# Full-height operands for the partial products of an adaLN/FFN/recurrent kernel, and a new place and count for its unread products

**Profiler page.** How to read it: one execution, slowest core, us unless ns; L and a number is a source line. 1 busy time by engine, 2 the same in 40 slices (tenths; PEclk the granted TensorE clock), 3 DMA queues, 4 the chain that set the end, 5 groups by cost and what they waited for, 6 DMA issues and landing times.

```text
span 1688.9 us, 100732 instructions
## 1 busy us (share of the span) xinstructions
PE 1615.6 (96%) x41341; PEld 1350.9 (80%) x41341; DVE 1328.6 (79%) x8590; ACT 1149.6 (68%) x7851; POOL 11.5 (1%) x12
## 2 busy tenths in 40 slices
PE   2699999999999999999999999999999999999998
PEld 1477788888878888888888888888888888888786
DVE  8688887878878787887878788787878878787674
ACT  1267776776767677676767767676776767667674
POOL 2000000000000000000000000000000000000000
PEclk7799899999999999999999999999999999999998
DMA  5000000000000000000000000000000000000000
GB/s 206 7 4 10 4 4 10 4 13 4 14 4 4 14 4 13 4 13 4 4 13 4 13 4 14 4 4 13 4 14 4 13 4 4 10 7 4 7 4 8
DMA packets 9581, 21.01 MB, mean 12 GB/s; under 512 B 1536, under 2 KB 7712, under 8 KB 8864
## 3 DMA queue, kind: packets, MB, share of 16 engines
q1 hardware_dynamic: 9120, 14.58, 2.5%
HBM read 12.48 MB, written 2.10 MB: 9 GB/s over the span
## 4 chain that ended last, share of the span: by engine, by line
PE 88%; DVE 5%; ACT 5%; issue 1%; DMA 0%; SPq 0%; DVEq 0%
PE gates L355 57%; PE mm_b L497 4%; PE mm_a L311 3%; PE mm_b L330 3%; PE turn_b L436 3%; PE turn_b L497 3%; ACT fold L678 3%; PE mm_b L426 3%; PE mm_a L426 3%; PE mm_a L344 2%; PE mm_b L311 2%; DVE state L919 1%; ACT pace L683 1%; PE mm_a L279 1%; PE mm_b L344 1%
## 5 line engine op out<-in xcount | busy, mean ns | idle before, releaser
L355 PEld LDWEIGHTS gates<-state,wr_h 128*128 128x128 f16 x36864 | 1027.6, 96 | 224.2 <-DVE state L919 200.0
L355 PE MATMUL gates<-state,wr_h 128*128 128x24 f16 x36864 | 1118.8, 178 | 21.4 <-DVE state L919 7.1
L678 ACT ACTIVATE fold<-gates 128x6 f32<-128x6 f32 x2048 | 364.6, 178 | 455.4 <-PE gates L355 432.9
L938 DVE TENSOR_TENSOR_SCAN cells<-fold 128x10 f32<-128x10 f32 x2048 | 364.6, 179 | 231.2 <-ACT fold L678 186.7
L919 DVE SCALAR_TENSOR_TENSOR state<-pace 128x2 f16<-128x2 f32 x2048 | 340.8, 167 | 89.0 <-ACT pace L686 3.1
L686 ACT ACTIVATE pace<-cells 128x2 f32<-128x2 f32 x2048 | 396.0, 205 | 0.2
L683 ACT ACTIVATE pace<-gates 128x2 f32<-128x2 f32 x2048 | 337.3, 165 | 0.0
L927 DVE TENSOR_TENSOR_SCAN state<-pace,state 128x5 f16<-128x5 f32 x2048 | 303.7, 169 | 0.0
L716 ACT ACTIVATE hist<-state 128x8 f16<-128x8 f16 x1024 | 226.2, 221 | 0.3 <-DVE state L927 0.3
L953 DVE COPY fold<-cells 128x4 f32<-128x4 f32 x1024 | 165.0, 161 | 0.0
L436 PE MATMUL turn_b<-w_h,hid_h 128*128 128x256 f16 x768 | 126.1, 276 | 0.8 <-DVE hid_h L988 0.8
(11 more groups left out here) (161 smaller groups left out, 1142.8 us busy)
## 6 DMA issues: line engine op xcount, KB each, us to landing
w_s<-in_w SPq DMA_DIRECT2D x2, 2048.0 KB, 14.6
xt_s<-in_xt SPq DMA_DIRECT2D x16, 128.0 KB, 2.4
x_s<-in_x SPq DMA_DIRECT2D x16, 128.0 KB, 2.0
out<-y_s SPq DMA_DIRECT2D x16, 128.0 KB, 2.0
wq_s<-in_w_gu SPq DMA_DIRECT2D x3, 384.0 KB, 6.7
wr_s<-in_wr SPq DMA_DIRECT2D x1, 768.0 KB, 8.7
wk_s<-in_wk SPq DMA_DIRECT2D x1, 768.0 KB, 9.8
wq_s<-in_w_down SPq DMA_DIRECT2D x2, 352.0 KB, 9.3
```

The source lines that it names most:

```text
L355: return pe.matmul(sums[:, :, :B], wr_h[:, w, k, g * D + m * P:g * D + (m + 1) * P], state[:, s % 2, part, k, :, 1].unsqueeze(1).to_broadc ...
L678: act.activation(fold[:, m * B:(m + 1) * B].rearrange("p b i q -> p b (i q)")[:, :, 4:7], gates[:, m, col:col + 3 * B].rearrange("p (q b) ...
L938: v.tensor_tensor_scan(cells[:, m * B:(m + 1) * B].rearrange("p b i -> p (b i)"), half[:, :, 0], half[:, :, 1], 0.0, ALU.subtract, ALU.mul ...
```

**Timings so far.**

| what | before |
| --- | --- |
| time, median of 3 (lowest to highest) | 1684.02 us (1684.0 to 1687.04) |
| the profiled execution's own time / its span | 1690.63 us / 1688.9 us |
| mean granted clock | 0.966 |
| PE, DVE, ACT busy | 1615.6 us (96%), 1328.6 us (79%), 1149.6 us (68%) |
| L355, recurrent products, x36864 | 1118.8 us busy, 178 ns each |
| L497, unread products | x280 into mm_b 102.9 us, x203 into turn_b 69.2 us |
| chain that ended last | PE 88%; DVE 5%; ACT 5%; issue 1% |

**Computes.**

```python
x = x + fp4_ffn(modulated(x, cond))       # down: y = h_q @ w_down.T, h_q has 704 = 5 * 128 + 64 columns
# recurrent layer, 1024 steps, two sequences, D = 256
gates = xp_t + h @ Wr
f, o, g = split(gates, 3)
c_new = c * sigmoid(f) + (1 - sigmoid(f)) * tanh(g)
h_new = sigmoid(o) * tanh(c_new)
# one expert out of E = 32 for each token
y = relu(relu(h @ w1[e] + b1[e]) @ w2[e] + b2[e])
x = x + y
```

**Modification.** The tiles `b2_s` and `oh_t` get 128 partitions instead of 32. VectorE zeroes them, and the sixth blocks of `hq_t` and `wdown_t`, at the start; the sixth down product and the bias product then read all 128 rows. The load of `b2_s` waits for those zeros. At s = 49 and 50 of chunks 1 to 14 the unread products stand behind `layer_one` (at 49: the turn of x1) instead of ahead of it, one at each place instead of two and one. In chunk 1 the steps 2 to 9 issue two unread products instead of one.

```diff
--- before.py
+++ after.py
@@ -82,7 +82,7 @@
         router_h = sb("router_h", [P, 2, KD, E], F16)
         rb_s = sb("rb_s", [P, E])
         b1_s = sb("b1_s", [P, NB])
-        b2_s = sb("b2_s", [E, D])
+        b2_s = sb("b2_s", [P, D])
 
 
         ident = sb("ident", [P, P])
@@ -137,7 +137,7 @@
         cand = sb("cand", [P, E])
         first_i = sb("first_i", [P, 1])
         onehot = sb("onehot", [P, E])
-        oh_t = sb("oh_t", [E, P])
+        oh_t = sb("oh_t", [P, P])
         oh_tb = sb("oh_tb", [P, P], BF16)
         hid = sb("hid", [P, NQ, GRP * P])
         hid_h = sb("hid_h", [P, 2, NQ, GRP * P], F16)
@@ -148,7 +148,7 @@
         in_small, in_w1, in_w2 = sem("in_small"), sem("in_w1"), sem("in_w2")
         in_x, in_xt = sem("in_x"), sem("in_xt")
 
-        consts, cleared, zeroed, ys_ready = sem("consts"), sem("cleared"), sem("zeroed"), sem("ys_ready")
+        consts, cleared, padded, zeroed, ys_ready = sem("consts"), sem("cleared"), sem("padded"), sem("zeroed"), sem("ys_ready")
         squared, var_done, var_ready, root_ready = sem("squared"), sem("var_done"), sem("var_ready"), sem("root_ready")
         wr_high, wr_split = sem("wr_high"), sem("wr_split")
         w_high, w_split, scaled = sem("w_high"), sem("w_split"), sem("scaled")
@@ -230,7 +230,8 @@
             sp.dma_start(router_s[:], router.rearrange("p k e -> p (k e)")).then_inc(in_small, 16)
             sp.dma_start(rb_s[:], router_b).then_inc(in_small, 16)
             sp.dma_start(b1_s[:], b1).then_inc(in_small, 16)
-            sp.dma_start(b2_s[:], b2).then_inc(in_small, 16)
+            sp.wait_ge(padded, 1)
+            sp.dma_start(b2_s[:E], b2).then_inc(in_small, 16)
             sp.dma_start(w1_s[:], w1.rearrange("p k h -> p (k h)")).then_inc(in_w1, 16)
             sp.dma_start(w2_s[:], w2.rearrange("p n d -> p (n d)")).then_inc(in_w2, 16)
             for n in range(1, CH):
@@ -326,8 +327,7 @@
             def down(n, f):
                 if f == 0:
                     pe.wait_ge(hq_kept, 2 * n + 2)
-                rows = rows_of(f)
-                mm = pe.matmul(mm_b[:, :D], hq_t[:rows, f], wdown_t[:rows, f], start=(f == 0), stop=(f == KF - 1))
+                mm = pe.matmul(mm_b[:, :D], hq_t[:, f], wdown_t[:, f], start=(f == 0), stop=(f == KF - 1))
                 if f == KF - 1:
                     mm.then_inc(down_done, 1)
 
@@ -515,16 +515,11 @@
                     if s == 2:
 
                         pe.wait_ge(xp_ready, 3 * (c + 1))
-                    idle(mm_b, 2 if s in (10, 12) else 1)
+                    idle(mm_b, 2 if s in (10, 12) or c == 1 else 1)
                 elif c and 33 <= s < 40:
                     if s == 33 and m >= 1:
                         pe.wait_ge(y_cut, m)
                     idle(turn_b, 1)
-                elif c and n < CH and s in (49, 50):
-                    if s == 49:
-
-                        pe.wait_ge(x1_ready, n + 1)
-                    idle(mm_b, 2 if s == 49 else 1)
                 if n < CH:
                     if m >= 0 and s == 42:
 
@@ -533,6 +528,9 @@
 
                         pe.wait_ge(hid_ready, m * NQ + 4)
                     layer_one(n, s)
+                    if c and s in (49, 50):
+
+                        idle(mm_b, 1)
                 if m >= 0:
                     if m >= 1:
                         layer_two_rest(m - 1, s)
@@ -688,7 +686,7 @@
             def keep_onehot(m):
                 act.wait_ge(oh_turned, m + 1)
                 act.activation(oh_tb[:E], turn_a[:E, :P], ACT.Copy)
-                act.activation(oh_t[:], turn_a[:E, :P], ACT.Copy).then_inc(oht_ready, 1)
+                act.activation(oh_t[:E], turn_a[:E, :P], ACT.Copy).then_inc(oht_ready, 1)
 
             def hidden(m, q, part, bk=None):
                 if part == 0:
@@ -750,7 +748,7 @@
                         split_high(split_places.index(s))
                     if s == 2:
                         act.activation(b1_s[:], b1_s[:], ACT.Copy, scale=GATE_SCALE).then_inc(scaled, 1)
-                        act.activation(b2_s[:], b2_s[:], ACT.Copy, scale=GATE_SCALE * W_SCALE).then_inc(scaled, 1)
+                        act.activation(b2_s[:E], b2_s[:E], ACT.Copy, scale=GATE_SCALE * W_SCALE).then_inc(scaled, 1)
                 if m >= 0:
                     if s == 16:
                         keep_onehot(m)
@@ -1024,7 +1022,12 @@
                         finish(m)
 
             v.memset(zeros[:], 0.0).then_inc(cleared, 1)
+
             v.memset(oh_tb[:], 0.0)
+            v.memset(oh_t[:], 0.0)
+            v.memset(hq_t[:, KF - 1], 0.0)
+            v.memset(wdown_t[:, KF - 1], 0.0)
+            v.memset(b2_s[:], 0.0).then_inc(padded, 1)
             clear = linked(v.memset(fold[:], 0.0))
             v.wait_ge(in_cond, 16)
             v.tensor_scalar(ys[:], cond_s[:], D ** -0.5, None, ALU.mult)
```

**Outcome.** The kernel now needs 0.97% less time.

| | before | after |
| --- | --- | --- |
| time, median (lowest to highest), 4 runs each | 1684.94 us (1684.0 to 1687.04) | 1668.91 us (1668.61 to 1669.43) |
| profiled execution: its time / its span | 1690.63 / 1688.9 us | 1668.61 / 1666.9 us |
| granted clock, mean | 0.966 | 0.994 |

The ratio is 0.9903, 95% interval 0.9886 to 0.9921: 16.0 us faster. The profiled executions lie further apart, 22.0 us, because the profiled execution of before was slower than its unprofiled ones; 6 us of the profiles' difference are not in the measured one. The mean clock holds more than the steps, too: ahead of the first step, from 30 to 60 us, the granted clock was 0.59 before and 1.00 after.

The account below looks back on a forecast made before the run. The recurrent chain bounds the kernel where the change acts; TensorE's filler work lengthens a step only when it overruns the wait for the new state. 1684.0 - 13.7 - 0.3 - 0.4 = 1669.6 us; predicted 1670 us, 1667 to 1679.

Parts of the forecast that it names:

- The partial products cost their own steps 0.13 us: Steps 47 and 48, with the 64-row and 32-row products: at 128 rows, 0.13 and 0.15 us less per chunk.
- Their idle rows lower the clock: Step 49, just behind the two partial products: their idle rows cause the 0.50 clock; 128 rows keep it full.
- The size of the gain per chunk: Steps 47 to 49: 0.13 + 0.15 + 0.70 = 0.98 us in each of 14 chunks, 13.7 us.
- The chunks 0 and 15, with one partial product each: Chunk 0 and chunk 15, one partial product each: 0.3 us gained together.
- the turn fits into its step: Turn of x1 at s = 49: no longer queued behind two unread products, it fits into its step.
- the 0.70 us counted for the turn: Step with two unread products and the turn of x1, 2.22 us in chunk 2: 0.70 us gained per chunk.
- Two unread products in chunk 1: Chunk 1, steps 2 to 9: a second unread product should hold up the clock, averaging 0.70; 0.4 us gained.
- The fear that the clock would fall at the x products, 1691 us: From s = 51: three half-clock steps could lose 0.5 us each, 7 us in all, 1691 us; chance of slower 0.04.
- the milder one, 1677 us: Clock still falls, a little later: only the partial products' 0.28 us and part of the turn's delay gained, near 1677 us.
- The zeros at the start: Start of the kernel: a few short fills while VectorE waits for its first input, costing nothing.

**Why the prediction was right, and where a term was mis-sized.**

The kernel went from 1684.94 to 1668.91 us, ratio 0.9903 (0.9886 to 0.9921). The main cause is that the sixth down product and the bias product now use all 128 rows: this alone, with the old order and number of the unread products, took the kernel from 1690.36 to 1671.87 us on one chip, ratio 0.9889 (0.9874 to 0.9903). That is more than the 16.0 us of the whole change, because the kernel before took 5 us longer on that chip; within the profiles the time from the first step to the last was 1581.6 us before, 1563.7 with the full heights alone and 1561.3 with the whole change. The full height acts in two ways.

- **The partial products cost their own steps 0.13 us.** The prediction took this from 1.65 and 1.67 us against 1.52 in chunk 2. Right: with the bias product alone at 32 rows its step took 1.650 us against 1.517, with the down product alone at 64 rows 1.650 against 1.521. The cost is the change of height, not the product: a 64-row product of 16 columns ahead of a full one did the same (1.67 and 1.65 us). The Trainium skill, TensorEngine Tiling (Array Packing), Key Properties, says that changing the tiling mode drains TensorE; the pauses of 0.08 us ahead of the 32-row product and 0.05 us behind it agree with that.

- **Their idle rows lower the clock.** The prediction took this from the fall of the granted clock to 0.50 just behind them. Right, but it was only argued then, and the pauses at the change of height were as good a reason. The runs part the two. With such pauses and all rows used, as two halves of 64 rows side by side or as full products behind a short 64-row one, the steps 47 and 48 stayed at 1.65 to 1.67 us and the clock fell in 0 of 14 chunks; before it fell in 13. With the new place of the unread products both partial products are needed: with both the clock fell in 7 chunks, with either one alone in none (one execution each). The Trainium skill, TensorE: Matmul & The Clock Gate, What's actually happening, says that the clock follows how busy TensorE has recently been. In this case the profile's busy time does not foretell the fall: in the two steps ahead of it in chunk 7 the products were busy 3.29 of 3.29 us and the weight loads 2.57, and with the halves, which had no fall behind these steps, 3.30 of 3.30 us and 2.58.

- **The size of the gain per chunk was mis-sized.** The forecast took 0.98 us per chunk from the steps 47 to 49 of chunk 2 and put step 50 at nothing. Chunk 2 is the mildest of the chunks with a fall: from chunk 4 on step 50 took 1.90 to 2.02 us, since the half clock lasted into it, against 1.52 in the changed kernel. The chunks 2 to 14 lost 1.2 to 1.6 us each against the changed kernel, and the profiled recurrence came out 20.3 us shorter, not the 14.4 forecast. That 1670 us still met 1668.9 was in part luck: the forecast counted from the unprofiled 1684.0 us, while the profiled execution, of which the steps are read, took 1690.63, from which the same terms give 1676. Chunk 1 had no fall at its end although it was counted among the 14; its steps 47 to 50 gave 0.29 us. A fall is not a fixed property of the instructions: with partial heights and the new place of the unread products, the same instructions of step 49 took 1.51 us in one chunk and 1.83 in another of the same execution. That the unprofiled runs of before had fewer falls would explain their 3.6 to 6.6 us, but no unprofiled run shows its falls, so this is not shown.

- **The chunks 0 and 15, with one partial product each.** Said: 0.3 us together. The step with the 64-row product took 1.64 us before and 1.51 after, that with the 32-row product 2.10 and 1.80, so 0.42 us. In chunk 15 this product stands at s = 42 behind two unread products.

- **The new place and number of the unread products.** Said: the turn fits into its step, with the clock at full. Right, but a small share: at full clock two unread products and the turn make a step of 1.595 us instead of 1.521, and step 50 shorter by 0.018, so 0.8 us in 14 chunks. Most of the 0.70 us counted for the turn was the half clock: with the full heights alone the step already took 1.595 us instead of 2.142. With partial heights the new order (and the second unread products of chunk 1) does more: the clock fell in 7 chunks rather than 13, and the kernel took 1681.01 us instead of 1690.36, ratio 0.9946 (0.9929 to 0.9962). The two gains overlap and do not add up.

- **Two unread products in chunk 1.** Said: 0.4 us. In the 16 us from 185 us on the granted clock went from 0.70 to 1.00. With one product and full heights chunk 1 took 98.02 us against 97.50; less the 0.14 us by which the chunks 2 to 14 of these two kernels differ as well (97.62 against 97.48 on the mean), that leaves 0.38 us. Right.

- **The fear that the clock would fall at the x products, 1691 us, did not come true:** steps 51 to 53 took 1.52 us on the mean of the chunks, at full clock. Nor did the milder one, 1677 us with the clock falling a little later: it fell in 0 of 14 chunks.

- **The zeros at the start cost nothing that shows.** The first recurrent step began at 81.8 us instead of 83.0, but the granted clock from 30 to 60 us was 0.59 before and 1.00 after, and it varies among kernels that all have the zeros: two with 0.59 began at 82.6 and 83.1 us, the five with 1.00 between 81.8 and 82.5. So these 1.2 us are not put down to the change.

Open: 1 to 2 ns in each of the other steps (all but 16, 33 and 47 to 51: 1.5214 us in the changed kernel, 1.5237 before, 1.5228 to 1.5233 in the six experiments), about 2 us over a thousand steps; what picks the chunks in which the clock falls; and whether one partial product alone would lower the clock with the old place and number of the unread products.

**What to carry to other kernels.**

A product over fewer than 128 rows among 128-row products cost more than its own time in this kernel: 0.13 us for going to another height and back, and, where two of them stood in neighbouring steps, a half clock that lengthened the next two steps by 0.6 and 0.5 us in most chunks (2.18 us against 1.60 and 1.99 against 1.50 in chunk 7). Zeros in the missing rows, set once, cost nothing that shows and took both away. Look for the step in which the clock has fallen, then at what ran in the two steps before it, and sum over all repetitions rather than from the first one: they were not alike.

**What the runs showed of the hardware that was not expected.**

- Rows that hold zeros kept the clock up here. With each of the two products done as two halves, the halves on rows 64 to 127 had nothing but zeros and the clock fell in 0 of 14 chunks, as in the changed kernel.
- Two 64-row products on different rows and banks started 0.01 us apart and together took as long as one: 0.71 us from the first start to the last end, against 0.70 us for the 64-row product alone in the kernel before.
- A 32-row product of 256 float32 columns took 0.69 us for its two passes, a full one 0.68: fewer rows saved no time. The Trainium skill, TensorE: Matmul & The Clock Gate, Why this matters for your kernels, says so of a 32-row product too.
